# A layer's weight setup run at the tail of the previous layer's engine programs, in a four-layer graph network kernel

**Profiler page.** One profiled execution on the slowest core, in us unless ns is written; L12 is line 12 of the kernel. 1 busy time (PEld: TensorE's weight loads), 2 busy tenths in 40 slices (PEclk: granted clock), 3 DMA queues, 4 the chain that ended last, 5 costly groups with the idle time before them and its releaser, 6 DMA issues. The chain is left out here.

```text
span 1880.5 us, 75019 instructions
## 1 busy us (share of the span) xinstructions
PE 1821.2 (97%) x31280; PEld 1739.5 (93%) x31280; DVE 1276.4 (68%) x2919; ACT 886.5 (47%) x1997; POOL 652.2 (35%) x841
## 2 busy tenths in 40 slices
PE   7999999799999899999999999999999889999998
PEld 7899999799999799999999999999999889999997
DVE  6777777577767545555565555555555569999997
ACT  5777777455555523333333333333333335555554
POOL 3565665222222110000000000000000068999897
PEclk9999999899999999999999999999999999999999
DMA  3322322443323211011111011110111012222222
GB/s 108 88 74 85 85 75 79 123 138 91 97 85 101 90 30 37 24 33 32 34 34 29 28 29 34 34 34 23 32 31 34 19 47 78 68 68 78 76 68 64
DMA packets 149459, 113.65 MB, mean 60 GB/s; under 512 B 43008, under 2 KB 148864, under 8 KB 149376
## 3 DMA queue, kind: packets, MB, share of 16 engines
q1 hardware_dynamic: 149376, 112.46, 20.6%
HBM read 78.87 MB, written 33.55 MB: 60 GB/s over the span
## 5 line engine op out<-in xcount | busy, mean ns | idle before, releaser
L281 POOL TENSOR_TENSOR ln_rstd<-ln_var_eps,minus_half 128x2 f32<-128x2 f32 x128 | 91.3, 713 | 979.6 <-DVE ln_var_eps L274 976.9
L188 PE MATMUL banks<-ln_hT_hi,square_w_hi_held 128*128 128x256 f32 x512 | 152.4, 298 | 3.9 <-DVE square_w_lo_held L675 3.2
L299 ACT ACTIVATE ln_h<-ln_x,ln_shift,ln_rstd 128x256 f32<-128x256 f32 x256 | 140.0, 601 | 25.0 <-DVE ln_shift L288 18.7
L188 PE MATMUL banks<-ln_hT_hi,l_g_w_hi 128*128 128x256 f32 x512 | 148.6, 290 | 2.5 <-PEq L2081 2.5
L1782 ACT ACTIVATE l_cat_hi<-banks 128x512 fp32r<-128x512 f32 x128 | 66.3, 603 | 172.7 <-PE banks L1986 172.7
L188 PE MATMUL banks<-l_wh_w_hi,ln_hT_hi 128*128 128x256 f32 (+1 forms) x512 | 145.2, 284 | 0.0
L188 PE MATMUL banks<-l_cat_hi,l_aw_hi 128*128 128x256 f32 x512 | 145.1, 283 | 0.0
L189 PE MATMUL banks<-ln_hT_lo,square_w_hi_held 128*128 128x256 f32 x512 | 143.6, 281 | 0.0
L190 PE MATMUL banks<-ln_hT_hi,square_w_lo_held 128*128 128x256 f32 x512 | 143.4, 280 | 0.0
L190 PE MATMUL banks<-ln_hT_hi,l_g_w_lo 128*128 128x256 f32 x512 | 142.5, 278 | 0.0
L190 PE MATMUL banks<-l_wh_w_hi,ln_hT_lo 128*128 128x256 f32 (+1 forms) x512 | 142.5, 278 | 0.0
(11 more groups left out here) (231 smaller groups left out, 6392.2 us busy)
## 6 DMA issues: line engine op xcount, KB each, us to landing
hidden<-y SPq DMA_DIRECT2D x96, 256.0 KB, 2.1
ln_x<-hidden SPq DMA_DIRECT2D x96, 256.0 KB, 2.7
x_res<-hidden SPq DMA_DIRECT2D x96, 256.0 KB, 2.9
ln_x<-x SPq DMA_DIRECT2D x32, 256.0 KB, 2.8
x_res<-x SPq DMA_DIRECT2D x32, 256.0 KB, 3.0
out<-y SPq DMA_DIRECT2D x32, 256.0 KB, 2.1
l_adj_u<-adj SPq DMA_DIRECT2D x96, 16.0 KB, 2.3
l_stage_attn<-L_attn SPq DMA_DIRECT2D x4, 256.0 KB, 3.2
```

What stands on the lines that cost most here:

```text
L188: nc.tensor.matmul(out, lhs(lh), rhs(rh), start=start, stop=False, skip_group_check=True)
L281: self.nc.gpsimd.tensor_tensor(self.rstd[:, g.slot], self.var_eps[:, g.slot], self.core.minus_half[:, 0:PAIRS], ALU.pow).then_inc(self.rst ...
L299: last = self.nc.scalar.activation(self.h[:, u, p, :], self.x[:, u, p, :], ACT.Relu, bias=self.shift[:, u, p:p + 1], scale=self.rstd[:, u, ...
```

**Timings so far.**

| what | value |
|---|---|
| median of three runs | 1881.68 us |
| the profiled execution's own time | 1882.32 us |
| its span | 1880.5 us |
| TensorE busy | 1821.2 us (97%) |
| VectorE busy | 1276.4 us (68%) |
| ScalarE busy | 886.5 us (47%) |
| GpSimd busy | 652.2 us (35%) |
| mean granted clock of TensorE | 0.988 of full speed |

**Computes.**

```python
def _L2(h, adj, W, bW, attn, A_w, fc_w, g1_w, g2_w, gbias):      # H = 4 heads, 256 wide each
    Wh = jnp.einsum('bni,hoi->bhno', h, W) + bW[None, :, None, :]
    e = jnp.einsum('bhno,hop->bhnp', Wh, attn)
    scores = jnp.einsum('bhnp,bhmp->bhnm', e, Wh)
    A_mat = jnp.tanh(jnp.where(adj[:, None, :, :], scores, 0.0))
    hp = jax.nn.relu(jnp.einsum('bhnm,bhmo->bhno', A_mat, Wh))
    cat = jnp.transpose(hp, (0, 2, 1, 3)).reshape(hp.shape[0], hp.shape[2], -1)
    ha = cat @ A_w.T
    hf = h @ fc_w.T
    coeff = jax.nn.sigmoid(hf @ g1_w.T + ha @ g2_w.T + gbias)
    return hf * coeff + ha * (1.0 - coeff)
```

**Patch.**

- `graph_attention_setup` and its block are gone. What it did on TensorE, ScalarE, VectorE and GpSimd is put behind the last step of layer 1's programs (`fold`, `split_hi`, `split_lo`, `split_wh_w_lo`), with the banks of PSUM in another order. The loads and the zeroing for layer 3's weights go there as well.
- The bias terms were matmuls of one column each (32 instructions of `l_stage_b_col<-l_stage_attn_wb` and 16 of the sort with the operands exchanged). Now each head has one product with the bias column broadcast over 128 columns as the stationary side and the 257 columns of `attn_wb` as the moving side; VectorE takes the diagonal out of it with the identity and a sum over the free axis.
- The remainder of the wide weight `wh_w` (2048 columns) moves from VectorE to GpSimd, in two instructions.
- The weight `aw` is loaded at the start of layer 2 and split within its first steps: ScalarE in step 1, GpSimd in step 2, all of it on GpSimd.
- `AHEAD` goes from 2 to 1 for all layers: the layer norm of the second group is done in step 1 of its own layer, its load in step 0.
- GpSimd waits for one more signal outside of the loop in layer 2.

```diff
-AHEAD = 2
+AHEAD = 1
@@ attention_layer: behind run_steps of each engine, only in layer 1
+                next_weights.load(sp)
+                next_weights.zero(pool)
+                products.split_wh_w_lo(pool)
+                products.split_hi(act)
+                products.split_lo(dve)
+                products.fold(pe)
@@ class GraphAttentionWeights
+        self.bank = lambda k: (4, 5, 6, 7, 1, 2)[k % 6]
+    def fold(self, pe):
+        nc, ps, H, CH = self.core.nc, self.core.ps, self.H, self.CH
+        pe.wait_ge(self.attn_wb_ready.sem, CH)
+        for k in range(CH + H):
+            if k < CH:
+                h, jc = divmod(k, KC)
+            else:
+                h = k - CH
+            if k >= 6:
+                pe.wait_ge(self.g_used.sem, k - 5)
+            for c in range(KC):
+                cc = h * KC + c
+                left = self.wb[:, cc, jc * P:(jc + 1) * P] if k < CH else self.b_col[:, cc:cc + 1].to_broadcast([P, P])
+                last = nc.tensor.matmul(ps[:, self.bank(k), 0:D + 1], left, self.attn_wb[:, cc, :],
+                                        start=c == 0, stop=c == KC - 1)
+            last.then_inc(self.g_in_psum.sem, 1)
+    def split_hi(self, act):
+        nc, ps, CH, HD = self.core.nc, self.core.ps, self.CH, self.H * D
+        nc.scalar.activation(self.sq_hi[:], self.sq[:], ACT.Copy).then_inc(self.sq_split.sem, 1)
+        nc.scalar.activation(self.half_gbias[:], self.gbias[:], ACT.Copy, scale=0.5)
+        for k in range(CH):
+            h, jc = divmod(k, KC)
+            if k == 6:
+                act.wait_ge(self.wh_w_loaded.sem, 16 * KC)
+                nc.scalar.activation(self.wh_w_hi[:, :, 0:HD], self.wh_w[:], ACT.Copy).then_inc(self.wh_w_split.sem, 1)
+            act.wait_ge(self.g_in_psum.sem, k + 1)
+            nc.scalar.activation(self.g_w_hi[:, h, jc], ps[:, self.bank(k), 0:D], ACT.Copy)
+            nc.scalar.activation(self.wh_w_hi[:, jc, HD + h:HD + h + 1], ps[:, self.bank(k), D:D + 1],
+                                 ACT.Copy).then_inc(self.g_hi.sem, 1)
+    def split_lo(self, dve):
+        nc, ps, H, CH, HD = self.core.nc, self.core.ps, self.H, self.CH, self.H * D
+        dve.wait_ge(self.sq_split.sem, 1)
+        nc.vector.tensor_tensor(self.sq_lo[:], self.sq[:], self.sq_hi[:], ALU.subtract)
+        for k in range(CH):
...
+            nc.vector.tensor_tensor(self.g_w_lo[:, h, jc], src[:, 0:D], self.g_w_hi[:, h, jc], ALU.subtract)
...
+        diagonal = self.wb[:, 0:H, 0:D].rearrange("p h (c j) -> p h c j", c=KC)
+        for h in range(H):
+            dve.wait_ge(self.g_in_psum.sem, CH + h + 1)
+            src = ps[:, self.bank(CH + h), :]
+            nc.vector.tensor_copy(self.wh_bias[:, HD + h:HD + h + 1], src[:, D:D + 1])
+            nc.vector.tensor_tensor(diagonal[:, h], src[:, 0:D].rearrange("p (c j) -> p c j", c=KC),
+                                    self.core.ident[:].unsqueeze(1).to_broadcast([P, KC, P]),
+                                    ALU.mult).then_inc(self.g_used.sem, 1)
+        dve.wait_ge(self.g_used.sem, CH + H)
+        nc.vector.reduce_sum(self.v_col[:], diagonal, AX.X)
+    def split_wh_w_lo(self, pool):
+        pool.wait_ge(self.wh_w_split.sem, 1)
+        for c in range(KC):
+            self.core.nc.gpsimd.tensor_tensor(self.wh_w_lo[:, c, 0:self.H * D], self.wh_w[:, c],
+                                              self.wh_w_hi[:, c, 0:self.H * D], ALU.subtract)
@@ graph_attention_layer
-    graph_attention_setup(core, weights, loaded_early, next_weights)
@@ sync, ahead of its steps
+            for k in range(0, CH, KC):
+                sp.dma_start(aw[:, k:k + KC], rows(w["AwT"])[:, k:k + KC]).then_inc(weights.aw_loaded.sem, 16)
@@ gpsimd, at the start of step 2
+                if first_products(g.back(1)):
+                    for k in range(0, CH, KC):
+                        pool.wait_ge(weights.aw_split.sem, k // KC + 1)
+                        last = nc.gpsimd.tensor_tensor(aw_lo[:, k:k + KC], aw[:, k:k + KC], aw_hi[:, k:k + KC], ALU.subtract)
+                    last.then_inc(aw_lo_ready.sem, 1)
...
+                    if g.reg is None:
+                        after(pool, adj_ready, c2)
@@ scalar, at the start of step 1
+                if first_products(g):
+                    act.wait_ge(weights.aw_loaded.sem, 16 * CH // KC)
+                    for k in range(0, CH, KC):
+                        nc.scalar.activation(aw_hi[:, k:k + KC], aw[:, k:k + KC], ACT.Copy).then_inc(weights.aw_split.sem, 1)
@@ tensor, ahead of the products with aw
+                    if first_products(g.back(1)):
+                        pe.wait_ge(aw_lo_ready.sem, 1)
-def graph_attention_setup(core, weights, loaded_early, next_weights):
...
```

More of the change, by code:

```diff
@@ L363, in attention_layer @@
 def attention_layer(core, ln, tag, x_dram, y_dram, adj, matrices, biases, heads, static_mask, weights, loaded_early,
-                    early, products=None):
+                    early, products=None, next_weights=None):
     nc, ps, groups = core.nc, core.ps, core.groups
@@ L563, in _ @@
             run_steps(pool, step, groups, 3 if direct else 2)
+            if products is not None:
+                next_weights.zero(pool)
+                products.split_wh_w_lo(pool)
         @block.scalar
@@ L1606, in __init__ @@
         self.wh_w = self.attn.rearrange("p (c q) n -> p c (q n)", c=KC)
+        self.H, self.CH = H, CH
+        self.bank = lambda k: (4, 5, 6, 7, 1, 2)[k % 6]
         self.wh_w_loaded = core.once("setup_wh_w_loaded_l2")
+        self.g_in_psum, self.g_used = core.once("setup_g_psum_l2"), core.once("setup_g_used_l2")
+        self.sq_split, self.g_hi = core.once("setup_sq_hi_l2"), core.once("setup_g_hi_l2")
+        self.wh_w_split, self.aw_split = core.once("setup_wh_w_hi_l2"), core.once("setup_aw_hi_l2")
+        self.aw_loaded = core.once("setup_aw_loaded_l2")
         self.core = core
@@ new lines, in split_lo @@
+    def split_lo(self, dve):
[3 more added lines that the diff above has]
+        for k in range(CH):
+            h, jc = divmod(k, KC)
+            dve.wait_ge(self.g_hi.sem, k + 1)
+            src = ps[:, self.bank(k), :]
+            nc.vector.tensor_tensor(self.g_w_lo[:, h, jc], src[:, 0:D], self.g_w_hi[:, h, jc], ALU.subtract)
+            nc.vector.tensor_tensor(self.wh_w_lo[:, jc, HD + h:HD + h + 1], src[:, D:D + 1],
+                                    self.wh_w_hi[:, jc, HD + h:HD + h + 1], ALU.subtract).then_inc(self.g_used.sem, 1)
+        diagonal = self.wb[:, 0:H, 0:D].rearrange("p h (c j) -> p h c j", c=KC)
[8 more added lines that the diff above has]
+        nc.vector.reduce_sum(self.v_col[:], diagonal, AX.X)
@@ L1665, in graph_attention_layer @@
         w = weights.w
+        aw = sb("aw", [P, CH, D])
         g_w_hi, g_w_lo, wh_w_hi, wh_w_lo = weights.g_w_hi, weights.g_w_lo, weights.wh_w_hi, weights.wh_w_lo
@@ L1721, in in_cat @@
                 "q j (p b t) -> q j p b t", p=PAIRS, b=2)[:, :, :, i % 2, :]
+        aw_lo_ready = core.once("setup_aw_lo_l2")
         block = ctx.enter_context(nc.Block())
@@ L2066, in graph_attention_layer @@
     core.end_layer(used)
-def graph_attention_setup(core, weights, loaded_early, next_weights):
[L2072 to L2173, removed]
-            nc.vector.tensor_copy(v_col[:], ps[:, B_V, 0:CH].rearrange("p (h c) -> p h c", h=H))
-            nc.vector.tensor_copy(wh_bias[:, HD:HD + H], ps[:, B_V, CH:CH + H]).then_inc(v_used.sem, 1)
-            dve.wait_ge(aw_split.sem, CH // KC)
-            nc.vector.tensor_tensor(aw_lo[:, CH // 2:], aw[:, CH // 2:], aw_hi[:, CH // 2:], ALU.subtract)
@@ L2203, in build @@
             attention_layer(core, ln, "l1", x[1], x[2], a["adj"], l1_matrices,
-                            (None, None, None, a["L1_bo"]), 4, None, square, l1_loads, l2_loads, graph_weights)
+                            (None, None, None, a["L1_bo"]), 4, None, square, l1_loads, l2_loads, graph_weights, last)
             ln.start_layer(x[2], True, x[3], False)
```

**Effect.** About level: a run takes 0.24% less time than it did.

The changed kernel takes 1877.64 us (median of 12 runs, 1874.85 to 1881.53), the kernel before 1881.82 us in the same twelve rounds (1879.9 to 1884.82). The ratio is 0.9976, 95% interval 0.9967 to 0.9984, so 3.0 to 6.2 us less. The profiled execution of the changed kernel took 1880.1 us, 2.5 us above its median; that of the kernel before 1882.32 us.

The account below looks back on a forecast made before the run. The prediction took TensorE to sit 19.5 us in layer 2's setup, ended by VectorE's last subtraction. Its terms, -5.5 + 1.5 - 2.5 + 2 = -4.5 us, gave 1877.2 us, between 1872.5 and 1882.0.

Parts of the forecast that it names:

- Layer 2 starts 5.5 us earlier: Setup between layers 1 and 2: layer 2's first matmul near 657 instead of 662.52, 1 us of it from the normalization.
- TensorE's products without a gap: Setup of layer 2: TensorE folds at once, and its folding and bias products end about 10.5 us after layer 1.
- the 1 us from the normalization no longer done at layer 1's end: End of layer 1: 1 us of the 5.5 us comes from a normalization no longer done there.
- The chain that opens layer 2: Before layer 2: wide weight's load, rounding roughly 5 us after layer 1, GpSimd's subtraction of 5 to 6 us.
- The second group's input and the transposes give back 1.5 us in layer 2: Layer 2: VectorE awaits input issued behind four loads before evacuating, and four transposes move in: about 1.5 us lost.
- 2.5 us gained at the end of layer 2, 2 us lost in layers 1 and 3: Layer 2's end: 2.5 us gained from waits there; layers 1 and 3 together: 2 us lost to the later second group.
- The way to the other side: Starts of layers 1, 2, 3 stall 3 us each, GpSimd ends as late as VectorE did: 1886 us; slower got 0.08.

**Why the time was right and one of its terms was not.**

**The main cause.** The kernel is faster because the setup of layer 2 became shorter ahead of layer 2's first matmul. With the setup in its new form and the layer norm left two groups ahead the kernel took 1877.84 us against 1883.75 us before (ratio 0.9968), as fast as the whole change (0.9971 in the same rounds, 0.9976 in the first twelve). From layer 1's last scores to layer 2's first matmul its trace took 29.65 us in place of 35.20, and from those scores to the first 64x64 scores of layer 2 (its third step) 50.53 us in place of 56.23. The layer norm one group ahead, alone, made the kernel slower (1888.42 us, ratio 1.002).

**What in the setup.** Most of the gain is there even when all engines still meet ahead of the setup, so by the times it is more in the amount and the order of its work than in the missing block. With the same new work in a block of its own the kernel took 1879.18 us, 0.9975 of the kernel before: 4.7 of the 6.0 us, with intervals that overlap. In its trace layer 2 started 31.35 us behind layer 1's last scores, so 3.85 of the 5.55 us are there with the block, and 1.70 come from its absence. That block took 12.96 us from its first matmul to layer 2's first (644.96 to 657.92), the old one 16.77 us (645.75 to 662.52). The old one ended with VectorE's queue: 2.28 us for the wide weight, a copy that waited for the bias products until 660.10, and 1.78 us for the last weight. The first of them is this row of the kernel before:

```profile
656.33 2.28 DVE L2172 TENSOR_TENSOR l_wh_w_lo<-l_stage_attn,l_wh_w_hi 128x2048 fp32r<-128x2048 f32 x1
```

The new one ends with GpSimd's 4.67 us, and the last weight is loaded and split under layer 2's first products. The bias form was tried alone: with one-column products again layer 2 started 0.94 us later. If these parts add up, about 2.9 us are left. Some 1.7 of them are the clock of the folding: its 32 products took 8.87 us in the old block, at 0.68 in the first 5.3 us, and 7.19 us at 1.00 in the new block, behind the same 2.70 us of idling. Whether that difference belongs to the kernels or to the two executions is not shown. The rest, which the last weight's leaving and GpSimd's taking the wide one would share, was not taken apart.

The next paragraphs take the steps of the forecast, which summed to 4.5 us less than before; each opens with a step as it was forecast.

**Layer 2 starts 5.5 us earlier.** It started 5.36 us earlier on the clock of the trace; measured from layer 1's last scores, as the sum needs it, it was 6.36 us, so the term was 0.9 us too small. Of its parts, TensorE's products without a gap were as forecast (10.6 us for 10.5), and so was the 1 us from the normalization no longer done at layer 1's end (0.85 us: 29.65 against 28.80). The chain that opens layer 2 was the forecast one, the load of the wide weight, its rounding, GpSimd's subtraction, with VectorE done shortly before (656.03 against 656.68). But the rounding began 7.2 us behind layer 1's last matmul and not 5, and the subtraction took 4.66 us and not 5 to 6; the two misses partly cancel.

**The second group's input and the transposes give back 1.5 us in layer 2.** This is the term that was mis-sized: 5.4 us in one trace, 3.1 in the other. I counted that the input is issued behind four loads and left out that it shares the queues with their 1 MB (4.1 and 5.5 us from issue to landing, 3.3 us when it was issued first), that TensorE would stop for it (2.62 and 1.27 us), and that the clock would be low for longer: 0.50 over the first 4.4 to 4.9 us of layer 2 in both traces, and 0.51 for 3.0 us more behind the longer stop. With the input issued ahead of the weight TensorE's wait was gone, and the steps to the first 64x64 scores took 22.50 us in place of 26.47 and 24.09. That is 1.5 us over the 21.03 us of the kernel before, the size that was forecast for the whole term.

**2.5 us gained at the end of layer 2, 2 us lost in layers 1 and 3.** The end of layer 2 was 2.1 us shorter. GpSimd's product of the mask no longer stood behind a root of the next layer (it began at 1488.67 in place of 1490.16), and four transposes with a wait of 2.23 us had moved away. Layer 1's start was 1.3 us longer (15.68 against 14.42), and the start of layer 3 0.7 us, from its first matmul to the second group's scores (20.83 against 20.09). Both terms hold in sign and size. By the forecast the one group ahead was to cost nothing (1 and 2.5 us gained, 1.5 and 2 us lost); alone it was a loss, 1.5 to 6.0 us.

**The way to the other side.** The forecast's rival had the starts of layers 1, 2 and 3 stall by 3 us each and GpSimd ending as late as VectorE had, for 1886 us. Only layer 2's start lost as much; GpSimd ended 5.4 us before the time at which VectorE's last subtraction had (656.68 against 662.03).

**The sum.** The forecast 1877.2 us is 0.4 us from the measured 1877.64. But by the terms as the first pair of traces has them (-6.4, +5.4, -2.1, +2.0) the change is worth about 1 us, and with the second trace of the change 2.9 us, where 4.5 were forecast and 4.2 measured. The times of those traced executions themselves differ from the one of the kernel before by 2.2 and 5.1 us, and one term varies by 2.4 us between two traces of one kernel. Where the rest of the 4.2 us lies is not shown, so a part of the agreement is luck.

**What to carry to other kernels.**

When work is moved out of a setup, list for each engine what its in-order queue meets first in the next stage: here a statistics instruction in front of an evacuation turned a late 256 KB load into a stall of TensorE, and issuing that load ahead of 1 MB of weights took the stall away. Before a block boundary is blamed for the time between two stages, put the same work back into a block: here 4.7 of 6.0 us of the gain stayed, though the intervals of the two overlap. A change of several parts is worth splitting even when it is faster as a whole, for one part can be paying for another.

**What the runs showed of the hardware.**

- TensorE's granted clock at a stage's start differs between kernels that idle alike: behind 2.46 us of idling the kernel before had 0.57 in its first 4.5 us of layer 2, behind 2.29 us the kernel with the setup in its own block had 1.00. What stood ahead of the idling differs (one-column products in the first, products of 257 columns in the second), and no run separates that from chance. Behind 3.50 us of idling the clock was 0.93 for 1.7 us and 0.50 afterwards, with TensorE busy throughout. The Trainium skill's page "TensorE: Matmul & The Clock Gate", section "What's actually happening", says that the number of slow matmuls changes from run to run of one kernel. The two traces of the changed kernel bear that out weakly: behind 3.94 and 3.88 us of idling layer 2 began with 26 and 28 matmuls at the lower clock, and behind its stall one trace had 0.51 and the other 1.00, but the stalls were 2.62 and 1.27 us long.
- One-column matmuls, back to back, did not hold the clock in one trace: it was 1.00 at their beginning and 0.57 over their last 4.9 us, while TensorE was busy for 4.87 of them. In the kernel before, the same 48 products ran at 0.95 over 5.7 us.
- GpSimd's subtractions of 512 columns took 1.26 and 3.31 us in the old setup; the longer one lay over VectorE's 2.28 us subtraction of two tiles in SBUF. In layer 2, beside VectorE's reads of PSUM, all four took 1.28 to 1.30 us. The Trainium skill's page "SBUF — State Buffer", section "SBUF: two separate sides", says that such a VectorE instruction and GpSimd hold a shared pair of ports in turn, each for a whole instruction; both numbers agree with it.
